# Sliding-window attention in steps of two units: a new order of work on four engines

### What is the reference?

```python
def sliding_attn(x, Wqkv, Wo):
    B, S, D = x.shape
    Hh, Wd_ = (N_HEADS, D // N_HEADS)          # 16, 8
    W = WINDOW                                 # 128
    qkv = linear(x, Wqkv).reshape(B, S, 3, Hh, Wd_)
    ...
    kk = jnp.concatenate([kp, kc], axis=3)     # the chunk before, this chunk
    vv = jnp.concatenate([vp, vc], axis=3)
    scores = jnp.einsum('bhcqd,bhckd->bhcqk', qc, kk) / np.sqrt(Wd_)
    mask = (kidx <= W + j) & (kidx >= j + 1) & ((kidx >= W) | (cidx > 0))
    scores = jnp.where(mask[None, None], scores, jnp.finfo(scores.dtype).min)
    attn = jax.nn.softmax(scores, axis=-1)
    out = jnp.einsum('bhcqk,bhckd->bhcqd', attn, vv)
    out = out.reshape(B, Hh, S, Wd_).transpose(0, 2, 1, 3).reshape(B, S, D)
    return linear(out, Wo)
```

### What was edited?

TensorE, ScalarE and VectorE now go in steps j of two units. In one step TensorE does: scores of unit 2j; the turn of the heads; the turn of the weights of units 2j-3 and 2j-2; the turn of the sums; the output projection; scores of unit 2j+1; the weighting of units 2j-6 and 2j-5. The weighted sums of a chunk fill the whole of bank 6 and are copied once, 512 wide, instead of twice 256 wide. The copied and the masked weights have rings of five buffers instead of three, in places that the loads of q and k leave (hence waits for `q_out` and `k_out`). GpSimd scatters a row every third unit. The loads of the experts' first weights are two a time in the last four pairs of chunks.

```diff
--- before.py
+++ after.py
@@ -268,10 +268,13 @@
         tiles4 = [a[:, 512 * i:512 * i + 512].rearrange("p (h k) -> p h k", h=HQ)
                   for a, n in ((SM, 8), (SM2, 3 * R3 - 6)) for i in range(n)]
 
-        P4, PT4 = [tiles4[0], tiles4[1], tiles4[7]], [tiles4[5], tiles4[6], tiles4[8]]
-        PC4 = [tiles4[9], tiles4[10], R2[:, 1536:2048].rearrange("p (h k) -> p h k", h=HQ)]
+        P4 = [tiles4[0], tiles4[1], tiles4[7]]
+
+        RT = 5
+        PT4 = [tiles4[i] for i in (5, 6, 8, 2, 3)]
+        PC4 = [tiles4[9], tiles4[10]] + [R2[:, 512 * i:512 * i + 512].rearrange("p (h k) -> p h k", h=HQ) for i in (3, 2)] + [tiles4[4]]
         ROT = 2 * NQ
-        OT = [BIG[:, o + 2 * P * i:o + 2 * P * i + 2 * P] for i in range(ROT // 2)]
+        OT = [BIG[:, o + NQ * P * i:o + NQ * P * i + NQ * P] for i in range(ROT // NQ)]
         o += ROT * P
         AO = [BIG[:, o + P * i:o + P * i + P] for i in range(2)]
         o += 2 * P
@@ -343,14 +346,20 @@
 
 
         N = NT * NQ
-        LAG_SUMS, LAG_HEADS, LAG_PROJ, LAG = 6, 7, 8, 11
+
+        STEPS = N // 2 + 5
 
 
         EARLY_ROWS = 40
         NFILL = (XTILES + FN - 1) // FN
 
-        def ends_chunk(i):
-            return 0 <= i < N and i % NQ == NQ - 1
+        def chunk_at(j, lag):
+
+            c = (j - lag) // 2
+            return c if (j - lag) % 2 == 0 and 0 <= c < NT else None
+
+        def units_at(*units):
+            return [i for i in units if 0 <= i < N]
 
         @block.sync
         def _(sp):
@@ -411,11 +420,11 @@
             sp.wait_ge(x3T_ready, NG)
             for i in range(2, NT // 2):
                 load_pair(i)
-                if i >= NT // 2 - E:
-                    e = i - NT // 2 + E
-                    if e == 0:
+                if i >= NT // 2 - 4:
+                    if i == NT // 2 - 4:
                         sp.wait_ge(xs_ready, 16 * NT * TOP)
-                    sp.dma_start(MW1[:, e, :], moe_w1[:, e, :]).then_inc(ld_w1, 16)
+                    for e in range(2 * (i - NT // 2 + 4), 2 * (i - NT // 2 + 5)):
+                        sp.dma_start(MW1[:, e, :], moe_w1[:, e, :]).then_inc(ld_w1, 16)
 
             meet(sp, 4)
             sp.dma_start(MW2, moe_w2).then_inc(ld_w2, 16)
@@ -555,15 +564,19 @@
 
             v_difference(0)
             for i in range(NT * NQ):
-                if i % 2 == 1 and EARLY_ROWS + i // 2 < NT * TOP:
-                    sort_row(EARLY_ROWS + i // 2)
-                if i >= QT * NQ + LAG and (i - LAG) % (QT * NQ) == 0:
-                    q = (i - LAG) // (QT * NQ) - 1
+                if i % 3 == 1 and EARLY_ROWS + i // 3 < NT * TOP:
+                    sort_row(EARLY_ROWS + i // 3)
+                if i >= QT * NQ + 9 and (i - 9) % (QT * NQ) == 0:
+                    q = (i - 9) // (QT * NQ) - 1
                     root("x3", q)
                 pool.wait_ge(pts_ready, i + 1)
-                if i >= R3:
-                    pool.wait_ge(pv_ready, i - R3 + 1)
-                nc.gpsimd.tensor_tensor(PC4[i % R3], PT4[i % R3], m2["maskcur"].unsqueeze(1).broadcast_to([P, HQ, P]),
+                if i == 3:
+                    pool.wait_ge(k_out[1], 16 * NG // 2)
+                if i == 4:
+                    pool.wait_ge(q_out[1], 16 * NG // 2)
+                if i >= RT:
+                    pool.wait_ge(pv_ready, i - RT + 1)
+                nc.gpsimd.tensor_tensor(PC4[i % RT], PT4[i % RT], m2["maskcur"].unsqueeze(1).broadcast_to([P, HQ, P]),
                                         ALU.mult).then_inc(pc_ready, 1)
                 if i % NQ == 1 and i < N - NQ:
                     v_difference(i // NQ + 1)
@@ -858,29 +871,28 @@
                 c, hq = i // NQ, i % NQ
                 first = c % (NT // B) == 0
                 pe.wait_ge(pc_ready, i + 1)
-                if i % 2 == 0 and i >= 2:
-                    pe.wait_ge(ot_copied, i // 2)
+                if hq == 0 and c >= 1:
+                    pe.wait_ge(ot_copied, c)
                 if hq == 0 and not first:
                     pe.wait_ge(vd_ready, c + 1)
                 for h in range(HQ):
 
                     hh = hq * HQ + h
-                    dst = bank[6][32 * h:32 * h + DHP, i % 2 * P:(i % 2 + 1) * P]
+                    dst = bank[6][32 * h:32 * h + DHP, hq * P:(hq + 1) * P]
                     if first:
-                        last = mm(dst, VN[:, c, hh, :], PT4[i % R3][:, h, :], start=True, stop=True)
+                        last = mm(dst, VN[:, c, hh, :], PT4[i % RT][:, h, :], start=True, stop=True)
                     else:
-                        mm(dst, VN[:, c - 1, hh, :], PT4[i % R3][:, h, :], start=True, stop=False)
-                        last = mm(dst, VD[:, c % 2, hh, :], PC4[i % R3][:, h, :], start=False, stop=True)
+                        mm(dst, VN[:, c - 1, hh, :], PT4[i % RT][:, h, :], start=True, stop=False)
+                        last = mm(dst, VD[:, c % 2, hh, :], PC4[i % RT][:, h, :], start=False, stop=True)
                 last.then_inc(pv_ready, 1)
 
 
             def sums_turn(c):
-                pe.wait_ge(ot_copied, NQ // 2 * (c + 1))
+                pe.wait_ge(ot_copied, c + 1)
                 if c >= 1:
                     pe.wait_ge(x3_done, c)
                 for hq in range(NQ):
-                    two = OT[(c * NQ + hq) % ROT // 2]
-                    last = tr(bank[7][:, hq * P:(hq + 1) * P], two[:, hq % 2 * P:(hq % 2 + 1) * P], ident)
+                    last = tr(bank[7][:, hq * P:(hq + 1) * P], OT[c % 2][:, hq * P:(hq + 1) * P], ident)
                 last.then_inc(o_turned, 1)
 
             def heads_turn(c):
@@ -909,25 +921,27 @@
                        stop=True).then_inc(gu_ready, 1)
 
             pe.wait_ge(zero_bank, 1)
-            for i in range(N + LAG):
-                if i < N:
+            for j in range(STEPS):
+                for i in units_at(2 * j):
                     scores(i)
-                if 2 <= i <= N + 1:
-                    weights_turn(i - 2)
-                if ends_chunk(i - LAG_SUMS):
-                    sums_turn((i - LAG_SUMS) // NQ)
-                if 4 <= i <= N + 3:
-                    weighted(i - 4)
-                if i == N + 4:
+                if chunk_at(j, 6) is not None:
+                    heads_turn(chunk_at(j, 6))
+                for i in units_at(2 * j - 3, 2 * j - 2):
+                    weights_turn(i)
+                if chunk_at(j, 5) is not None:
+                    sums_turn(chunk_at(j, 5))
+                if chunk_at(j, 6) is not None:
+                    out_proj(chunk_at(j, 6))
+                for i in units_at(2 * j + 1):
+                    scores(i)
+                for i in units_at(2 * j - 6, 2 * j - 5):
+                    weighted(i)
+                if j == N // 2 + 2:
                     pe.wait_ge(p_ready, N)
                     pe.wait_ge(pts_ready, N)
                     ff_turn(0)
-                if i == N + 5:
+                if j == N // 2 + 3:
                     gate_up(0, range(2))
-                if ends_chunk(i - LAG_HEADS):
-                    heads_turn((i - LAG_HEADS) // NQ)
-                if ends_chunk(i - LAG_PROJ):
-                    out_proj((i - LAG_PROJ) // NQ)
 
             for g in range(NG + 2):
                 if 1 <= g < NG:
@@ -1182,29 +1196,35 @@
 
             ends = [0] + [act.value_load(BII[0:1, e:e + 1], min_val=e + 1, max_val=NBLK) for e in range(E)]
 
-            def sums_copied(j):
-
-                act.wait_ge(pv_ready, 2 * j + 2)
-                if 2 * j >= ROT:
-                    act.wait_ge(o_turned, (2 * j - ROT) // NQ + 1)
-                nc.scalar.copy(OT[j % (ROT // 2)], bank[6][:, 0:2 * P]).then_inc(ot_copied, 1)
+            def sums_copied(c):
+                act.wait_ge(pv_ready, NQ * (c + 1))
+                if c >= 2:
+                    act.wait_ge(o_turned, c - 1)
+                nc.scalar.copy(OT[c % 2], bank[6]).then_inc(ot_copied, 1)
+
+            def turned_heads(c):
+                act.wait_ge(aoT_ready, c + 1)
+                if c >= 2:
+                    act.wait_ge(at_ready, c - 1)
+                nc.scalar.copy(aoT[c % 2], bank[7][:, 0:P]).then_inc(aoTs_ready, 1)
 
             def exps(i):
                 act.wait_ge(d_ready, i + 1)
                 if i >= R3:
                     act.wait_ge(pt_ready, i - R3 + 1)
                 for h in range(HQ):
-                    if h == 1 and i >= 5 and i % 2 == 1:
-                        sums_copied((i - 5) // 2)
                     last = A(P4[i % R3][:, h, :], PSQ[i % 2][:, h, P:2 * P], ACT.Exp, bias=NM[:, i % 2, h:h + 1])
                 last.then_inc(p_ready, 1)
 
             def turned(i):
                 act.wait_ge(pt_ready, i + 1)
-                if i >= R3:
-                    act.wait_ge(pv_ready, i - R3 + 1)
-                    act.wait_ge(pc_ready, i - R3 + 1)
-                nc.scalar.copy(PT4[i % R3], bank4[4 + i % 2]).then_inc(pts_ready, 1)
+                if i == 3:
```

(53 more changed lines are left out.)

### What does the profiler show before the change?

The page is one execution under the profiler, slowest core; times in us unless marked ns, Lnnn a source line. Parts: engine busy times, 40 slices in busy tenths (PEclk is TensorE's granted clock), DMA queues, the critical chain, the costliest instruction groups (busy, mean ns, idle before and its releaser), DMA issues.

```text
span 798.9 us, 16802 instructions
## 1 busy us (share of the span) xinstructions
PE 643.1 (80%) x5346; PEld 444.2 (56%) x5346; DVE 527.8 (66%) x1475; ACT 474.3 (59%) x1248; POOL 421.1 (53%) x385
## 2 busy tenths in 40 slices
PE   0688865877696389988889999988999999999950
PEld 0344463755444245555545655544556799998940
DVE  6989963855976578787888888845555443343328
ACT  2533303466487499988888989974432456555530
POOL 4866100580376799999667767745000145454430
PEclk9879977577698789999999999999999999999985
DMA  8153100000034974651966640002000022222229
GB/s 283 28 119 91 39 27 0 0 1 1 17 134 134 226 173 93 93 80 41 111 87 92 81 64 2 3 1 106 2 0 1 24 76 67 70 66 67 76 87 269
DMA packets 77798, 58.56 MB, mean 73 GB/s; under 512 B 6688, under 2 KB 73760, under 8 KB 77472
## 3 DMA queue, kind: packets, MB, share of 16 engines
q1 hardware_dynamic: 73312, 48.69, 28.3%
q0 software_dynamic: 4416, 8.99, 3.8%
HBM read 34.82 MB, written 22.83 MB: 72 GB/s over the span
## 4 chain that ended last, share of the span: by engine, by line
PE 20%; DVE 15%; issue 11%; DMA 9%; POOL 8%; ACT 5%; DVEq 1%; POOLq 0%; SPq 0%; ACTq 0%
DMA y_by_choice<-BIG,DSTI 8%; DVE PS L1730 5%; PE PS L944 4%; PE PS L907 3%; POOL SM L566 3%; POOL x_sorted L538 3%; PE PS L908 3%; PE PS L973 2%; PE PS L965 2%; DVE NM L1732 2%; DVE ACC L1826 2%; ACT SM L1199 2%; POOL R L566 2%; PE PS L892 1%; PE PS L844 1%
## 5 line engine op out<-in xcount | busy, mean ns | idle before, releaser
L1199 ACT ACTIVATE SM<-PS,NM 128x128 f32<-128x128 f32 x512 | 156.3, 382 | 28.4 <-DVE NM L1732 26.8
L585 POOL DMA_INDIRECT y_by_choice<-BIG,DSTI x72 | 69.1, 959 | 153.7 <-DVE BIG L1820 145.1
L566 POOL TENSOR_TENSOR SM<-SM,M 128x512 f32<-128x512 f32 x86 | 109.5, 1276 | 28.1 <-ACT SM L1207 20.8
L1730 DVE COPY_PREDICATED PS<-M,PS 128x512 f32<-128x512 uint32 x120 | 82.7, 690 | 35.5 <-PE PS L844 34.8
L459 POOL TENSOR_TENSOR RS<-VE,MH 128x8 f32<-128x8 f32 (+1 forms) x25 | 41.5, 1665 | 107.9 <-DVE VE L1307 71.2
L1269 ACT ACTIVATE BIG<-PS,CO 128x256 f32<-128x256 f32 x144 | 63.7, 474 | 55.7 <-PE PS L965 55.7
L1732 DVE TENSOR_REDUCE NM<-PS 128x4 f32<-128x512 f32 x128 | 88.5, 691 | 4.4
L854 PE MATMUL PS<-M,SM 128*128 128x128 f32 x512 | 85.7, 291 | 2.2 <-ACT SM L1199 2.1
L538 POOL DMA_INDIRECT x_sorted<-BIG,PJI x64 | 66.9, 1045 | 29.8 <-issue 29.8
L1207 ACT COPY SM<-PS 128x512 f32<-128x512 f32 x128 | 79.0, 617 | 3.7 <-PE PS L854 2.5
L973 PE MATMUL PS<-BIG 128*128 128x128 f32 x576 | 70.7, 276 | 1.0 <-DVE BIG L1820 1.0
(11 more groups left out here) (291 smaller groups left out, 1310.9 us busy)
## 6 DMA issues: line engine op xcount, KB each, us to landing
x_sorted<-SM SPq DMA_DIRECT2D x7, 715.0 KB, 5.9
BIG<-x_sorted SPq DMA_DIRECT2D x37, 130.0 KB, 2.2
BIG<-y_by_choice SPq DMA_DIRECT2D x16, 256.0 KB, 5.1
BIG<-k_parts SPq DMA_DIRECT2D x28, 144.0 KB
q_parts<-SM SPq DMA_DIRECT2D x8, 384.0 KB, 2.6
k_parts<-R SPq DMA_DIRECT2D x8, 384.0 KB, 3.4
BIG<-q_parts SPq DMA_DIRECT2D x32, 96.0 KB
BIG<-k_parts SPq DMA_DIRECT2D x32, 96.0 KB
```

The source lines that it names most:

```text
L566: nc.gpsimd.tensor_tensor(PC4[i % R3], PT4[i % R3], m2["maskcur"].unsqueeze(1).broadcast_to([P, HQ, P]), ALU.mult).then_inc(pc_ready, 1)
L585: pool.indirect_dma_start(y_dram, bass.IndirectOffsetOnAxis(ap=DSTI[:, t:t + 1], axis=0), YB[t], None).then_inc(y_sent[t], 16)
L1199: last = A(P4[i % R3][:, h, :], PSQ[i % 2][:, h, P:2 * P], ACT.Exp, bias=NM[:, i % 2, h:h + 1])
L1730: st(V.copy_predicated(cur, maskp, NGT if first else prev))
```

### What were the times without the change?

| what | value |
|---|---|
| time, median of 3 runs | 801.37 us (796.95 to 803.57) |
| profiled execution, its own time | 800.76 us |
| its span | 798.9 us |
| busy, whole span: PE / DVE / ACT / POOL | 643.1 / 527.8 / 474.3 / 421.1 us |
| busy in 440 to 460 us of the span (in 20 us): PE / DVE / ACT / POOL | 18.61 / 16.94 / 18.87 / 15.03 us |
| DVE masking merge, maximum (L1730, L1732), mean | 690, 691 ns |
| DVE reciprocal and division of the heads (L1741, L1743), mean | 247, 292 ns |
| ACT copy of the sums, 256 wide (L1190), mean | 389 ns |
| ACT copy of the heads (L1230), mean | 282 ns |
| PE output projection (L892), one stretch of it in the timeline | 0.49 us |

### What was expected?

A closed loop through ScalarE, TensorE and VectorE was to bound the attention stage: 8.1 us a chunk against 7.6, 15 us over 32 chunks, less 2 us for scatters, so 801.4 + 13 = 814 us, range 793 to 828.

### What happened to the run time?

New time over old: 1.019, so slower.

The changed kernel takes 814.63 us (median of 4 runs, 814.34 to 816.23) against 800.12 us before: a ratio of 1.019, with a 95% interval of 1.016 to 1.022. It is slower by about 14 us.

The account below looks back on a forecast made before the run.

Parts of the forecast that it names:

- The term for the loop: Attention stage: closed loop makes a chunk 8.1 us against 7.6; over 32 chunks 15 us lost.
- the term for the thinner scatters: Attention stage: GpSimd's scatters thin out, giving back 2 us where they held GpSimd up.
- the step with the projection: Attention stage: head copy 0.2, projection 0.5, scores 0.4, softmax input 1.4, exponentials 1.1, about 3.7 us.
- The work saved: Attention stage: one 512-wide copy (about 0.6) for two 256-wide (0.37 each); two of six array switches, each near 0.2 us.
- a way to the other side: Attention stage: loop has slack, ScalarE saturated at about 7.2 us a chunk, 788 us; faster by over 1%: 0.2.
- the step with the sums: Attention stage: odd exponentials wait for sums' copy and turn; about 4.4 us with hand-overs, ScalarE's own work about 3.7.

### Why was the prediction right, and where steps of it missed?

The forecast was 814 us, slower, and 814.6 us came. The mechanism it rested on was there: a closed loop sets the pace of every quiet chunk. The hit to within 1 us is luck, though. The term for the loop was about twice too large (15 us, where all of the change but the thinner scatters cost 7.6), the term for the thinner scatters had the wrong sign (2 us of gain, where they cost 6.5), and the two errors cancelled.

**The main cause: a closed loop through three engines.** The new order puts the turn of the sums ahead of the odd unit's scores on TensorE, and the division of the heads ahead of that unit's softmax input on VectorE. The turn waits for ScalarE's copy of the sums, that copy stands behind the odd exponentials, and the next odd exponentials need the odd scores and their softmax input. The forecast gave this loop 4.4 us and the step with the projection 3.7; the trace shows 4.31 and 3.66, together 7.97 us a chunk against the 8.1 forecast. With nothing but the turn of the sums (and the division behind it) moved behind the odd scores, a chunk fell to 7.18 us and the kernel from 814.6 to 790.8 us. With the projection and the residual alone moved behind them, it took 801.3 us. Same work in the same blocks of two units; only the place of a wait differs.

**The work saved bought nothing while the loop was closed.** Idle time at the switches of TensorE's array, ahead of the turn of the weights, fell from 6.5 to 1.7 us in 60 us. The Trainium skill, page "TensorEngine Tiling (Array Packing)", section "Key Properties", says that a change of tiling mode drains TensorE; the gaps of 0.17 to 0.22 us at most such changes in this trace agree. The forecast had named a way to the other side, in which nothing but ScalarE's own work sets the pace, at 7.2 us a chunk and 788 us. It could not come about in the order as changed. With the turn of the sums and the projection both moved behind the odd scores the chunk took 6.92 us, against 7.41 in quiet chunks before, and the kernel 792.1 us. Most of that gain is ScalarE's waiting and not its work: it was busy for 7.00 of the 7.41 us before and for 6.88 of the 6.92. What the saved switches gave was not measured alone.

**ScalarE's own need was mis-sized.** The forecast had about 3.7 us for ScalarE in the step with the sums, which made the price of the loop 0.7 us (4.4 less 3.7). With the turn of the sums moved, that step took 3.52 us with no idle time, so the price was 0.8 us a chunk (4.31 less 3.52).

**The loop's cost against the kernel before was mis-sized.** The forecast set 8.1 against 7.6 us for all 32 chunks, which is 16 us (it wrote 15). The 7.6 was an average over quiet and disturbed chunks. Before, the first 13 chunk periods took 105.3 us, so the loop added nothing there (104.6), and twelve later ones took 91.3 us against 96.4 now. With the scatters put back to every second unit, the rest of the change cost 7.6 us.

**Thinner scatters: this step failed.** The forecast gave them 2 us of gain. In the old order they do lift the early pace: 7.41 instead of 7.87 us a chunk. In the changed kernel the loop, at 7.98 us, hid that limit, and the thinning only carried the scatters six chunks further, into the stretch with the first chunks of the second batch. With the scatters put back to every second unit the changed kernel took 808.1 instead of 814.6 us. In the four chunks around 400 to 440 us VectorE was held 3.2 and 3.6 us while GpSimd worked without a gap, TensorE ran out of work for 3.57 and 2.95 us, and its granted clock fell to 0.50 each time. With dense scatters these chunks took 33.6 instead of 40.0 us, and the clock did not fall. The Trainium skill, page "SBUF — State Buffer", section "SBUF: two separate sides", says that VectorE and GpSimd share one pair of ports as an exclusive lock, which a VectorE operation with two SBUF inputs needs against a GpSimd operation that reads SBUF. The trace agrees on who is held: the held merge reads mask and data from SBUF and took 3.57 us, while none of the 120 merges with the data in PSUM took over 0.70. The hold lasted longer than any one GpSimd operation in it (1.3 us at most). That the lock is the mechanism was not isolated by a run of its own.

**The sum.** New order with dense scatters: 808.1 against 800.5 us, 7.6 more. Thinning on top: 6.5 more. Together 14.1, and 14.5 was measured against the kernel before of its own series. The forecast had 15 less 2: the loop cost half of its term, and the scatters cost where they were to give.

**What the moved loads were for.** Thinner scatters alone, in the kernel before, took 816.3 us, because q and k of later chunks stood in the queue of loads behind weights that wait for the last scatter. With the weights moved too it took 800.1 us. The forecast passed over this part of the change: it makes the thinning possible. It was not run alone.

### What carries over to other kernels?

Where several engines run fixed orders, follow each hand-over once around: where the cycle from an instruction back to its next instance is longer than the work of the busiest engine, the cycle sets the pace (here 7.97 us against 6.93 of ScalarE's work). Work for the end of a chunk belongs behind the instruction that feeds the busiest engine, even if it was ready to stand with its like. Work that is spread thinner also lasts longer: look at what it then meets, and at what waits for its last piece.

### What did the runs show of the hardware?

- A VectorE operation on 128x8 numbers took 3.23 us, and 4.31 us in the kernel with the turn of the sums and the projection both moved, against 0.17 us where nothing held it. It was held through several GpSimd operations one behind another, not through one: in the first case through the rest of a scatter and 2.50 us of two masking operations, in the second through four operations from 345.55 to 349.76 us. It ended 0.03 us behind the last of them both times.
- The granted clock of TensorE fell to 0.50 behind idle stretches of 3.57 and 2.95 us in the changed kernel, and behind one of 2.99 us in the old order with thinner scatters and later weight loads, where two chunks then took 10.9 and 11.0 instead of about 7.4 us. In the changed kernel TensorE thus lost time to a hold of VectorE twice, first in a wait and then at the lower clock.
- The quiet chunk had the same length to 0.01 us for many chunks on end (7.97 and 7.98 us). Before, 7.41 us was as steady, with ScalarE nearly full; a steady pace alone does not tell a loop from a full engine, the idle time ahead of the busiest engine does (8.2 against 3.0 us in 60).
